# Householder tridiagonalisation in a graph-layer kernel: panels of 16 columns, the reflector formed a column later, row products in one piece

## What was changed

Panels hold 16 columns. With more than two blocks the row product is made in one part, so the sum of squares comes after all of it on TensorE and the root after all of its copy on ScalarE. The reflector v of a column is written to `VW` one column later, beside the w column, and x lies in two buffers in turn. The two reciprocals of a column are one instruction on two elements. ScalarE puts A's column into a slot of `C`, so that one sum makes the corrected column of A and the correction of y; with one or two blocks left it puts `pcol` there as well. With one or two blocks left ScalarE also makes both copies at a panel's end, and TensorE runs 1024 columns of fill between the sum of squares and the next product.

```diff
-NB_PANEL = 8
+NB_PANEL = 16
-FILL_DOTS, FILL_NEXT, FILL_PANEL = 2048, 1536, 1536
+FILL_ROWS, FILL_DOTS, FILL_NEXT, FILL_PANEL = 1024, 2048, 1536, 1536
...
 def parts_of(w0):
     W = NC - w0
     mid = (w0 + W // 2) * P
-    return [(w0 * P, mid), (mid, N)] if W > 2 else [(w0 * P, N)]
+    return [(w0 * P, N)]
...
-        vp = M.sb("vp", [P, NC, 32])
+        vp = M.sb("vp", [P, 2, NC, 32])
-        C = M.sb("C", [P, 2, NC, 2 * nb])
-        cor = M.sb("cor", [P, 2, NC])
+        C = M.sb("C", [P, 2, NC, 1 + 2 * nb])
+        ya = M.sb("ya", [P, 2, NC])
+        a_col = ya[:, 1, :]
...
                     if n and part == 0:
                         norm()
                 if n:
+                    if W <= 2:
+                        keep_clock(FILL_ROWS)
                     pe.wait_ge(S["rows_copied"], parts_before[k] + len(parts) - 1)
                     pe.wait_ge(S["w_ready"], k)
...
+            def v_stored(k):
+                w0 = shape_of(k)[0]
+                act.wait_ge(S["w_ready"], k + 1)
+                o.plain(copy(G.V[:, w0:NC, k], VW[:, w0:NC, 0, 2 * (k % nb)]))
...
                 if k:
                     scalars_of_w(k - 1)
+                if n:
+                    o.plain(copy(C[:, 1, w0:NC, 0], A[:, w0:NC, k + 1]))
...
                         copy(panelT[0:2 * nb, 0, w0 * P:N], prow[0:2 * nb, 0, w0 * P:N]).then_inc(S["transposes_copied"], 1)
+                        if W <= 2:
+                            act.wait_ge(S["transposed"], 2 * ended(k - 1) + 2)
+                            copy(panelT[0:2 * nb, 1, w0 * P:N],
+                                 prow[0:2 * nb, 1, w0 * P:N]).then_inc(S["transposes_copied"], 1)
...
                     copy(zr[0:32 * W, 0, 0:n], zrow[len(parts) - 1][0:32 * W, 0:n]).then_inc(S["zrow_copied"], 1)
+                    if W <= 2:
+                        act.wait_ge(S["pcol_ready"], k + 1)
+                        copy(C[:, 0, w0:NC, 0], pcol[:, w0:NC]).then_inc(S["pcol_copied"], 1)
+                if k:
+                    v_stored(k - 1)
                 act.wait_ge(S["scalars_ready"], k + 1)
...
-                act.wait_ge(S["v_ready"], k + 1)
-                o.plain(copy(G.V[:, w0:NC, k], VW[:, w0:NC, 0, n]))
                 act.wait_ge(S["a_col_ready"], k + 1)
...
-            def w_column(k):
+            def vectors_of(k, y):
...
+                o.plain(stt(flat[:, blocks, 2 * t:2 * t + 2 * nb + 2:2 * nb + 1],
+                            pivot[:, p, 0:W].unsqueeze(2).broadcast_to(pair), s,
+                            vp[:, k % 2, blocks, 0].unsqueeze(2).broadcast_to(pair), ALU.mult, ALU.add))
+                o.plain(stt(m1[:, blocks], a_col[:, blocks], s, y[:, blocks], ALU.mult, ALU.add))
                 o.settle()
                 dve.wait_ge(S["dots_taken"], k + 1)
...
                 if k:
-                    o.plain(stt(m1[:, old], a_col[:, old], G.s_b[:, k - 1:k], y[:, old], ALU.mult, ALU.add))
                     if W != shape_of(k - 1)[1]:
                         o.plain(dv.memset(zr[:, 0, :], 0.0))
-                    w_column(k - 1)
+                    vectors_of(k - 1, y)
...
-                o.plain(ts(den, s, nrm[:, 1:2], s, ALU.add, ALU.mult))
-                o.then(dv.reciprocal(r, s))
-                o.then(dv.reciprocal(tau, den))
+                o.then(ts(den, s, nrm[:, 1:2], s, ALU.add, ALU.mult))
+                o.then(dv.reciprocal(G.inverses[:, :, k], G.scales[:, :, k]))
                 dve.sem_inc(S["scalars_ready"], 1)
                 if n == 0 and k:
                     update(k - 1)
-                stt(flat[:, blocks, n:n + 2 * nb + 2:2 * nb + 1], pivot[:, p, 0:W].unsqueeze(2).broadcast_to(pair), s,
-                    x.unsqueeze(2).broadcast_to(pair), ALU.mult, ALU.add).then_inc(S["v_ready"], 1)
                 if n:
                     dve.wait_ge(S["z_ready"], z_before[k] + 1)
                     wide = [P, 2, W, n]
-                    o.then(tt(C[:, :, blocks, 0:n], VW[:, blocks, 0, 0:n].unsqueeze(1).broadcast_to(wide),
+                    o.then(tt(C[:, :, blocks, 1:1 + n], VW[:, blocks, 0, 0:n].unsqueeze(1).broadcast_to(wide),
                               zz[:, :, 0:n].unsqueeze(2).broadcast_to(wide), ALU.mult))
-                    o.then(dv.reduce_sum(cor[:, :, blocks], C[:, :, blocks, 0:n], AX))
-                    tt(a_col[:, blocks], cor[:, 1, blocks], A[:, blocks, k + 1], ALU.add).then_inc(S["a_col_ready"], 1)
-                    dve.wait_ge(S["pcol_ready"], k + 1)
-                    o.then(tt(y[:, blocks], pcol[:, blocks], cor[:, 0, blocks], ALU.add))
+                    if W <= 2:
+                        dve.wait_ge(S["pcol_copied"], copied_before[k] + 1)
+                    dv.reduce_sum(ya[:, :, blocks], C[:, :, blocks, 0:1 + n], AX).then_inc(S["a_col_ready"], 1)
+                    dve.wait_ge(S["a_col_ready"], k + 1)
+                    y = ya[:, 0, :]
+                    if W > 2:
+                        y = yw
+                        dve.wait_ge(S["pcol_ready"], k + 1)
+                        o.then(tt(y[:, blocks], pcol[:, blocks], ya[:, 0, blocks], ALU.add))
```

More of the change, by code:

```diff
@@ L229, in tridiagonalise @@
         rym = M.sb("rym", [P, NC])
-        y = M.sb("y", [P, NC])
-        a_col = M.sb("a_col", [P, NC])
+        yw = M.sb("yw", [P, NC])
         m1 = M.sb("m1", [P, NC])
         m2 = M.sb("m2", [P, NC])
-        C = M.sb("C", [P, 2, NC, 2 * nb])
-        cor = M.sb("cor", [P, 2, NC])
+        C = M.sb("C", [P, 2, NC, 1 + 2 * nb])
+        ya = M.sb("ya", [P, 2, NC])
         rows = M.sb("rows", [P, N])
@@ L242, in tridiagonalise @@
         zeros = M.sb("zeros", [P, N], mybir.dt.bfloat16)
-        sc = M.sb("sc", [P, 11])
-        sg, root, rcp, tw, den, r, op, c0, c1, es, hh = (sc[:, i:i + 1] for i in range(11))
+        sc = M.sb("sc", [P, 9])
+        sg, root, rcp, tw, op, c0, c1, es, hh = (sc[:, i:i + 1] for i in range(9))
+        a_col = ya[:, 1, :]
         trailing = M.ps("trailing", [P, NC - 1, N])
@@ L255, in tridiagonalise @@
         names = ("dve_order", "act_order", "setup", "first_entry", "first_sum", "first_stored", "x_ready", "norm_in",
-                 "norm_ready", "root_ready", "scalars_ready", "v_ready", "rows_ready", "rows_copied", "zrow_ready",
-                 "zrow_copied", "z_ready", "pcol_ready", "a_col_ready", "a_pivot_in", "dots_in", "dots_ready", "dots_read", "dots_taken", "w_ready",
+                 "norm_ready", "root_ready", "scalars_ready", "rows_ready", "rows_copied", "zrow_ready",
+                 "zrow_copied", "z_ready", "pcol_ready", "pcol_copied", "a_col_ready", "a_pivot_in", "dots_in", "dots_ready", "dots_read", "dots_taken", "w_ready",
                  "transposed", "transposes_copied", "updates_ready", "A_updated", "leaf_order")
@@ L265, in tridiagonalise @@
             parts_before.append(parts_before[-1] + len(parts_of(shape_of(k)[0])))
+        copied_before = [0]
+        for k in range(COLUMNS):
+            copied_before.append(copied_before[-1] + (1 if k % nb and shape_of(k)[1] <= 2 else 0))
         z_before = [0]
@@ L318, in _ @@
                         end_of_panel(k - 1)
+                x = vp[:, k % 2]
                 for part, (lo, hi) in enumerate(parts):
@@ L322, in _ @@
                     for i in range(W):
-                        last = mm(prow[32 * i:32 * i + 32, part, lo:hi], vp[:, w0 + i, :], A[:, w0 + i, lo:hi],
+                        last = mm(prow[32 * i:32 * i + 32, part, lo:hi], x[:, w0 + i, :], A[:, w0 + i, lo:hi],
                                   start=True, stop=True)
@@ L331, in _ @@
                     for i in range(W):
-                        last = mm(zrow[len(parts) - 1][32 * i:32 * i + 32, 0:n], vp[:, w0 + i, :], WVn[:, w0 + i, :],
+                        last = mm(zrow[len(parts) - 1][32 * i:32 * i + 32, 0:n], x[:, w0 + i, :], WVn[:, w0 + i, :],
                                   start=True, stop=True)
@@ L403, in _ @@
             scalars_of_w(COLUMNS - 1)
+            v_stored(COLUMNS - 1)
         @block.gpsimd
@@ L423, in _ @@
             dve.sem_inc(S["first_entry"], 1)
-            for tile in (rows, zeros, vp, VW, sel, zr, pivot, panelT, sa):
+            for tile in (rows, zeros, vp, C, VW, sel, zr, pivot, panelT, sa):
                 o.plain(dv.memset(tile[:], 0.0))
@@ L437, in _ @@
             dve.wait_ge(S["first_sum"], 1)
-            o.then(tt(vp[:, :, 0], A[:, :, 0], below[:, 0, :], ALU.mult))
-            stt(vp[:, :, 0], pivot[:, 0, :], NUDGE, vp[:, :, 0], ALU.mult, ALU.add).then_inc(S["x_ready"], 1)
+            o.then(tt(vp[:, 0, :, 0], A[:, :, 0], below[:, 0, :], ALU.mult))
+            stt(vp[:, 0, :, 0], pivot[:, 0, :], NUDGE, vp[:, 0, :, 0], ALU.mult, ALU.add).then_inc(S["x_ready"], 1)
             dve.wait_ge(S["x_ready"], 1)
             dve.sem_inc(S["setup"], 1)
-            def w_column(k):
+            def vectors_of(k, y):
@@ L444, in w_column @@
                 w0, W, p = shape_of(k)
                 t = k % nb
```

(37 more changed lines are left out.)

## What the kernel has to compute

```python
def _L0_gnn_ref(features, A, W1, b1, W2, b2):        # A is 512 x 512, features 16 x 512 x 128
    deg = jnp.sum(A, axis=0) + jnp.sum(A, axis=1) - jnp.diagonal(A)
    d_inv_sqrt = jnp.where(deg > 0, jax.lax.rsqrt(deg), 0.0)
    L_norm = d_inv_sqrt[:, None] * (jnp.diag(deg) - A) * d_inv_sqrt[None, :]
    _, U = jnp.linalg.eigh(L_norm)
    agg = jnp.einsum('mn,bnd->bmd', U.T, features)
    h = jax.nn.relu(agg @ W1 + b1)
    return jnp.einsum('nm,bmd->bnd', U, h @ W2 + b2)

x = x + _L0_gnn_ref(_layernorm(x), adj, ...)
x = x + _L0_ffn_ref(_layernorm(x), ...)              # 8 experts, the best one per row
```

## The kernel as it stood

| what | value |
|---|---|
| time, median of 2 runs | 5853.91 us (5852.01 to 5855.8) |
| profiled execution: its own time | 5859.11 us |
| profiled execution: span | 5857.3 us |
| mean granted TensorE clock over the span | 0.747 |
| PE busy | 4048.4 us (69%) |
| DVE busy | 3897.0 us (67%) |
| ACT busy | 2015.0 us (34%) |
| L323, row product, PE | x4336, 499.7 us busy, mean 408 ns |
| L385, copy of the row, ACT | x766, 253.1 us busy, mean 330 ns |
| L491, reciprocal, DVE | x511, 83.7 us busy, mean 164 ns |
| L382, copy of the transposed panel, ACT | x63, first at 99.3 us, last at 3305.2 us |

### Its profile

One profiled execution on the slowest core, in us unless ns is written; L12 is line 12 of the kernel. 1 busy time (PEld: TensorE's weight loads), 2 busy tenths in 40 slices (PEclk: granted clock), 3 DMA queues, 4 the chain that ended last, 5 costly groups with the idle time before them and its releaser, 6 DMA issues. The chain is left out here.

```text
span 5857.3 us, 77685 instructions
## 1 busy us (share of the span) xinstructions
PE 4048.4 (69%) x19932; PEld 2055.9 (35%) x19932; DVE 3897.0 (67%) x19095; ACT 2015.0 (34%) x7232; POOL 1429.4 (24%) x4913
## 2 busy tenths in 40 slices
PE   7899998888888888888888724323200044599999
PEld 4444444444444444444444301101100032244444
DVE  6667667777776666666666688888888833334444
ACT  2444434444443333333333365566400000011211
POOL 0777777777777600000000000000000000000000
PEclk8888889999986666656666666666655567799999
DMA  0000000000000000000000000000000010000000
GB/s 8 1 1 2 1 1 1 1 1 1 1 1 1 1 1 1 1 1 1 1 1 1 1 0 0 0 0 0 0 0 0 0 47 0 0 2 7 7 5 7
DMA packets 17622, 16.27 MB, mean 3 GB/s; under 512 B 1880, under 2 KB 14560, under 8 KB 17248
## 3 DMA queue, kind: packets, MB, share of 16 engines
q1 hardware_dynamic: 17248, 12.02, 0.7%
HBM read 7.83 MB, written 4.19 MB: 2 GB/s over the span
## 5 line engine op out<-in xcount | busy, mean ns | idle before, releaser
L279 PE MATMUL h_trailing<-h_zeros 128*128 128x512 bf16 x3766 | 1357.0, 491 | 0.0
L279 PEld LDWEIGHTS h_trailing<-h_zeros 128*128 128x128 bf16 x3766 | 467.5, 144 | 304.7 <-issue 189.9
L323 PE MATMUL h_prow<-A,h_vp 128*32 128x256 f32 (+1 forms) x4336 | 499.7, 408 | 82.1 <-DVE A L462 47.6
L806 PE MATMUL ev_pairs<-ev_sgn,ev_ident_bf 128*128 128x480 bf16 x256 | 125.1, 489 | 538.2 <-ACT ev_sgn L773 538.2
L1496 PE MATMUL ffn_pE<-fWd,ffn_hT 128*128 128x512 f32 x1024 | 478.9, 628 | 0.0
L385 ACT COPY h_rows<-h_prow 128x256 f32<-128x256 f32 (+3 forms) x766 | 253.1, 330 | 610.7 <-PE h_prow L323 586.5
L344 PE MATMUL h_dve_bank<-h_sel,h_rows 128*128 128x1 f32 x2552 | 441.8, 270 | 18.5 <-ACT h_rows L385 18.5
L344 PEld LDWEIGHTS h_dve_bank<-h_sel,h_rows 128*128 128x128 f32 x2552 | 395.2, 215 | 51.9 <-issue 41.7
L359 ACT ACTIVATE t_b<-h_dve_bank,h_sc 128x1 f32<-128x1 f32 x511 | 133.5, 261 | 748.3 <-DVE h_sc L534 748.3
L656 POOL TENSOR_TENSOR leaf_qi<-leaf_q,leaf_minus 1x2 f32<-1x2 f32 x540 | 374.6, 694 | 42.3
L839 DVE SCALAR_TENSOR_TENSOR ev_H<-ev_H,ev_ne2s,ev_t 128x120 f32<-128x120 f32 x992 | 341.2, 344 | 35.5
(11 more groups left out here) (486 smaller groups left out, 7897.9 us busy)
## 6 DMA issues: line engine op xcount, KB each, us to landing
out_y<-X SPq DMA_DIRECT2D x16, 256.0 KB, 2.3
fWd<-in_L_ffn_Wd SPq DMA_DIRECT2D x8, 256.0 KB
A<-in_adj SPq DMA_DIRECT2D x1, 1024.0 KB, 5.2
fW<-in_L_ffn_W SPq DMA_DIRECT2D x1, 256.0 KB
gW<-in_L_gnn_W SPq DMA_DIRECT2D x2, 64.0 KB
X<-in_x SPq DMA_DIRECT2D x4, 0.5 KB, 9.5
gb<-in_L_gnn_b SPq DMA_DIRECT2D x1, 64.0 KB
gb<-in_L_gnn_b SPq DMA_DIRECT2D x1, 0.5 KB
```

Source lines behind the costliest of these rows:

```text
L279: nc.tensor.matmul(spare[:, 0:n], zeros[:, 0:P], zeros[:, 0:n], start=True, stop=True)
L323: last = mm(prow[32 * i:32 * i + 32, part, lo:hi], vp[:, w0 + i, :], A[:, w0 + i, lo:hi], start=True, stop=True)
```

## A guess before measuring

The prediction took the 511 serial reflector columns, each one chain through VectorE, TensorE and ScalarE, as well over half the span. Terms -200 + 90 - 50 - 40 = -200 us gave 5,655 us, range 5,530 to 5,780.

## Measured

The kernel now needs 3.0% more time.

The kernel became slower: 6029.16 us (median of 2 runs, 6023.85 to 6034.48) against 5853.91 us, a ratio of 1.0304 with a 95% interval of 1.0279 to 1.0329.

A forecast was written before the change was run, and what follows sets the result against it.

The forecast's parts named there:

- the price of the unsplit product: With three or four blocks: later root and other small terms, net +0.35 us over 255 columns, 90 us more.
- the later root: With three or four blocks the root waits for the whole row product: 0.55 us more a column.
- the other small terms: Three or four blocks: correction rows add 0.1 us; merged reciprocal, moved store of v and dropped add give back about 0.3.
- The strongest way to the other side: Three and four blocks: lower clock, half a microsecond more on 255 columns; last two stages lose 90 us; near 5,870 us.
- The other half of this way: With two or one blocks, new fills and the wait for copied products cost the last two stages their 90 us.
- The panel ends: Panels of 16 drop 32 of 63 ends, each 6.3 us more than another column: 200 us less.
- the wider sums: Longer correction rows, with three or four blocks, add an estimated 0.1 us a column.
- a shorter chain: With one or two blocks, no split to lose: about 0.2 us less over 256 columns, 50 us less.
- a better clock: Last two stages: half as many panel ends, with lower-clock columns after them, and the fills ahead give perhaps 40 us back.

## Review

### Why the prediction was wrong

The main cause of the measured outcome is that the row product is no longer split while four or three blocks are left. Put back alone in the changed kernel, the split brought the time from 6029 to 5585 us; taken alone out of the kernel before, it brought the time from 5846 to 6177 us.

- **The step that failed** is the price of the unsplit product. The prediction took 0.55 us a column for the later root, 140 us over 255 columns, and with the other small terms "Net +0.35 over 255 columns: 90 us more". It counted the later root at a clock that stays as it was. The direct part was sized well: from x to the reciprocal of the root it is 0.62 us more at the full clock (2.19 against 1.57). But TensorE's granted clock fell from 0.86 and 0.96 to 0.72 and 0.73, and what the chain waits for on TensorE took longer with it. In the changed kernel with four blocks left, columns wholly at the higher level took 5.8 us (only 3 columns) and those wholly at the lower one 8.8 us (median of 15); with the split put back nearly all ran at the higher one, in 5.2 us (medians, columns that begin a panel left out). The cost of the unsplit product was 444 us (6029 less 5585), of which more fill (matmuls of zeros) alone, with the chain as it was, took back 289 us. With the halves kept in the changed kernel and only the sum of squares and the root put behind the second half, it took 309 us more than with the split as it was, at a clock of 0.76 and 0.77: the late root is enough to bring the clock down.

- **The strongest way to the other side** was the one that happened, with too small a price and too small a chance. It named a clock that falls because longer columns hold the same fills, and gave half a microsecond to each of 255 columns. With the split back a column took on average 715.84 / 126 = 5.7 us with four blocks and 698.04 / 128 = 5.5 us with three; without it 7.7 and 7.0. The trace before could have given a nearer price: its stage with four blocks has columns at both levels, 5.4 us wholly at the higher one (median of 31) and 7.8 us wholly at the lower one (4 columns). How far the clock would fall it could not tell. The other half of this way, a loss in the last two stages, did not come: they became 71 us shorter.

- **The panel ends**: 200 us were expected from 32 fewer, at 6.3 us each in all four stages. The mechanism was right, the size too large: with panels of 8 put back in the changed kernel the loop took 133 us more. That is net of the wider sums, for which the prediction took 0.1 us a column in half of the columns; the two were not measured apart. The 6.3 us came from the stage with three blocks, and an average of 6.7 to 6.8 us in two other stages was taken as a sign that it holds there. In the last two it does not: in the trace before, a column that begins a panel took 14.1, 11.1, 9.5 and 8.0 us in the four stages and the others 5.9, 5.3, 6.4 and 5.9, so that an end cost 8.3, 5.9, 3.1 and 2.1 us. With two blocks the average is high because the ordinary columns are slow, at a clock of 0.66. At these prices eight fewer ends in each stage give an estimated 154 us.

- **The last two stages**: 50 us from a shorter chain and 40 us from a better clock were expected beside the panel ends. The clock did rise, from 0.66 and 0.62 to 0.82 and 0.77. But with panels of 8 put back, at 0.82 and 0.68, the two stages took 835.7 and 812.5 us, against 872.3 and 792.2 in the kernel before: about 16 us less, not 90 (the 40 us counted in part on half as many ends, which this comparison leaves out). The traces show where the better clock was lost: columns wholly at the lower level became longer, from 7.1 to 7.8 us with two blocks and from 6.2 to 6.9 with one (medians), and those wholly at the higher one with one block took 5.3 us both before (only 2 columns) and after. The fill that was added in these stages is a likely reason for the first; it was not tried apart. And the ground given for the 40 us, that columns just after a panel end ran at the lower clock, does not fit the trace before with two blocks left: the column that begins a panel and the two behind it ran at a mean clock of 0.72, 0.75 and 0.86, the five after them at 0.52 to 0.64; with one block left there was no such order.

- **The sum without the failed term**: leaving out the 140 us for the later root, the prediction's other terms add up to a gain of about 340 us; the change without the unsplit product is worth 261 us (5846 less 5585). The rest of the miss lies, as far as the runs show it, in the panel ends and the last two stages.

By the Trainium skill, TensorE: Matmul & The Clock Gate, Part 1 (What's actually happening), the lower clock is the default and activity releases it. The trace agrees: with more matmuls of zeros, and nothing else, the clock of the two stages rose from 0.72 and 0.73 to 0.91 and 0.97 and the kernel became 289 us faster.

### What to carry to other kernels

In a chain where TensorE's result is waited for in every round, put the small product that the next engine needs between the halves of the large one and not behind it; the copy behind it follows the same order on ScalarE. (Ahead of the whole large product was not tried.) Price a longer round at both levels of the clock, with columns of the same stage that already ran at the lower one, before calling a delay small. And price a panel's end, or whatever comes once in many rounds, in each stage by itself: here it cost 8.3 us in one and 2.1 in another. And look at the granted clock stage by stage: over the whole span it moved from 0.747 to 0.740 only, while two stages went from 0.86 and 0.96 to 0.72 and 0.73 and the other two rose.

### What the runs showed of the hardware

The granted clock fell without any long idle time of TensorE. Its longest wait between two matmuls was 0.94 us in the stage with four blocks of the changed kernel and 0.81 us in the one with three, in columns of 7.7 and 7.0 us on average, and these stages stood at 0.72 and 0.73. In a column with four blocks in which it fell, the engine had waited 0.81 us before the z product (the small matmul that VectorE's corrections wait for) and had matmuls in front of it and behind it. That one wait is not the cause by itself: the column ahead had the same without a fall, and with the product in halves but the root late the wait was mostly gone and the clock still 0.76 and 0.77. With the product in halves and the root between them, the stages held 0.99 and 0.98. Which property of the longer column the clock answers to stays open.

At the lower clock a column gets longer once more. Matmuls of zeros that take 0.81 us at the full clock took 1.44 us at the lower one, and as they are queued ahead of the product that waits for x, the product began 0.57 us after x in place of 0.05 us. Whether this in turn keeps the clock down was not tried apart. A change that put the root 0.62 us later in the chain at the full clock cost 2.0 us in an average column with four blocks (7.7 against 5.7) and 1.5 us with three.
